# Second layer norm split between ScalarE and wide VectorE operations, with the engines' orders rewritten

### What does this kernel compute?

```python
x = x + conv3x3(_gn(x), conv_weight) + conv_bias
t = _to_tokens(x)                        # 1024 tokens x 128 channels per image
t = t + attn(_ln_t(t))                   # below
t = t + ffn(_ln_t(t))
x = _from_tokens(t, x)

def attn(x):
    xn = x / norm(x)
    sim = softmax(xn @ xn.T / 0.5, axis=-1)
    sim = sim + softmax(sim, axis=-2)
    y = x - 0.1 * (sim @ x)
    mu, var = mean(y), var(y)
    return (y - mu) / sqrt(var + 1e-6) * ln_weight + ln_bias   # "second layer norm"

def ffn(x):
    top_p, top_i = top_k(softmax(x @ router_w + router_b), 2)
    top_p = top_p / sum(top_p)
    return sum_k top_p[k] * (x @ expert_w[top_i[k]] + expert_b[top_i[k]])
```

### What does the change do?

The second norm's `(y - mu) * rs` becomes `y * rs + (-mu * rs)` in eight activations of ScalarE (`second_norm`); GpSimd forms the bias `l2nb`, VectorE the negated mean `l2nm`. `residual_norm` on VectorE keeps the product with the weight and the sum with `x1b`, each one instruction per half. The order of calls is rewritten on all five engines, and AHEAD, BEHIND go from 4, 3 to 3, 5. What each other helper computes is the same.

```diff
-AHEAD, BEHIND = 4, 3
+AHEAD, BEHIND = 3, 5
...
+                def second_norm(g, h):
+                    act.wait_ge(s_l2nb, g.n + 1)
+                    for t in of_half(h):
+                        i_ = A.activation(yv[:, t, :], yv[:, t, :], ACT.Identity,
+                                          scale=l2rs[:, t:t + 1], bias=l2nb[:, t:t + 1])
+                    i_.then_inc(s_yn, 1)
...
                 def second_scale(g):
-                    pool.wait_ge(s_l2ve, g.n + 1)
-                    pool.wait_ge(s_t1, NH * g.n)
+                    pool.wait_ge(s_l2ve, 2 * g.n + 2)
+                    pool.wait_ge(s_yn, NH * g.n)
                     inv_sqrt(l2rs[:], l2ve[:]).then_inc(s_l2rs, 1)
+                    pool.wait_ge(s_l2rs, g.n + 1)
+                    G.tensor_tensor(l2nb[:], l2nm[:], l2rs[:], ALU.mult).then_inc(s_l2nb, 1)
...
                     V.tensor_scalar(l2ve[:], l2mv[:, :, 1], ATTN_EPS, None, ALU.add).then_inc(s_l2ve, 1)
+                    dve.wait_ge(s_l2nb, g.n)
+                    V.tensor_scalar(l2nm[:], l2mv[:, :, 0], -1.0, None, ALU.mult).then_inc(s_l2ve, 1)
 
                 def residual_norm(g, h):
-                    dve.wait_ge(s_l2rs, g.n + 1)
+                    dve.wait_ge(s_yn, NH * g.n + h + 1)
+                    V.tensor_tensor(half_t(yv, h), half_t(yv, h), lnw[:].unsqueeze(1).to_broadcast([P, TPH, C]),
+                                    ALU.mult).then_inc(s_l2q, 1)
                     dve.wait_ge(s_x1b, g.n + 1)
                     dve.wait_ge(s_t1_ps, count(NH * (g.n - 2) + h + 1))
-                    for t in of_half(h):
-                        i_ = V.scalar_tensor_tensor(out=yv[:, t, :], in0=yv[:, t, :], scalar=l2mv[:, t, 0:1],
-                                                    in1=lnw[:], op0=ALU.subtract, op1=ALU.mult)
-                    i_.then_inc(s_l2q, 1)
                     dve.wait_ge(s_l2q, NH * g.n + h + 1)
-                    for t in of_half(h):
-                        i_ = V.scalar_tensor_tensor(out=t1[g.par][:, t, :], in0=yv[:, t, :], scalar=l2rs[:, t:t + 1],
-                                                    in1=x1b[g.par][:, t, :], op0=ALU.mult, op1=ALU.add)
-                    i_.then_inc(s_t1, 1)
+                    V.tensor_tensor(flat(t1[g.par], h), flat(yv, h), flat(x1b[g.par], h),
+                                    ALU.add).then_inc(s_t1, 1)
```

More of the change, by code:

```diff
@@ L148, in build @@
         l2rs = sb("l2rs", [P, T])
+        l2nm = sb("l2nm", [P, T])
+        l2nb = sb("l2nb", [P, T])
         t1 = [sb(f"t1_{p}", [P, T, C]) for p in range(2)]
@@ L257, in build @@
         s_outc = sem("s_outc")
+        s_l2nb = sem("s_l2nb")
+        s_yn = sem("s_yn")
         s_stored = [sem(f"s_stored{h}") for h in range(NH)]
@@ L315, in run @@
             def run(it):
-                next4, past2, past3 = (it.image(d) for d in (4, -2, -3))
+                next2, past3, past4, past5 = (it.image(d) for d in (2, -3, -4, -5))
                 def load(g):
@@ L338, in spread_gates @@
                                  gate_rows[g.par][e:e + 1, :].to_broadcast([P, HW])).then_inc(s_spread[e], 16)
-                if past3:
[L341 to L355, removed]
+                if past4:
+                    spread_gates(past4, 1)
+                    spread_gates(past4, 2)
+                    spread_gates(past4, 3)
+                    spread_gates(past4, 4)
+                    spread_gates(past4, 5)
+                if past5:
+                    store(past5)
+                if past4:
+                    spread_gates(past4, 6)
+                    spread_gates(past4, 7)
+                if next2:
+                    load(next2)
+                if past3:
+                    store_gates(past3)
+                    spread_gates(past3, 0)
             iterations(sp, NB, run)
@@ L368, in run @@
             def run(it):
-                next3, next2, next1, now, past1, past2, past3 = (it.image(d) for d in (3, 2, 1, 0, -1, -2, -3))
+                next3, next2, next1, now, past1, past2 = (it.image(d) for d in (3, 2, 1, 0, -1, -2))
                 if next2:
-                    reader = (s_gve, next2.n + 1)
+                    reader = (s_x1t, NH * next2.n + 1)
+                elif past1:
+                    reader = (s_zT, NH * past1.n + 2)
                 elif past2:
-                    reader = (s_lg, past2.n + 1)
+                    reader = (s_gt, 2 * NH * past2.n + 4)
                 elif next1:
@@ L379, in run @@
                     reader = (s_rb, NH * now.n + 2)
-                elif past3:
-                    reader = (s_gt, 2 * NH * past3.n + 4)
                 else:
@@ L503, in misc_gates @@
                     m.then_inc(s_gt_ps, 1)
[L505 to L518, removed]
                 if now:
@@ L521, in run @@
                 if next2:
-                    conv(next2, 1, 0, 9)
+                    misc_x1(next2, 1)
                 if next1:
                     sim(next1, 6)
[L525 to L533, removed]
+                if past2:
+                    expert(past2, 0)
                 if next1:
                     sim(next1, 7)
[L536 to L539, removed]
                 if now:
                     attend(now, 4)
+                if past2:
+                    expert_bias(past2)
                 if next1:
                     misc_rinv(next1, 0)
+                if past2:
+                    add_t1(past2, 0)
                 if now:
@@ L547, in run @@
                     misc_rinv(next1, 1)
[L548 to L553, removed]
                 if past2:
@@ L557, in run @@
                     misc_xn(next2, 0)
+                if now:
+                    attend(now, 6)
                 if past2:
-                    add_t1(past2, 0)
                     expert(past2, 2)
@@ L562, in run @@
                     misc_xn(next2, 1)
+                if now:
+                    attend(now, 7)
                 if past2:
                     add_t1(past2, 1)
-                    expert(past2, 3)
                 if past1:
@@ L568, in run @@
                 if past2:
-                    expert(past2, 4)
+                    expert(past2, 3)
+                if next3:
+                    misc_gmean(next3)
                 if next2:
@@ L572, in run @@
                 if next3:
[L573 to L576, removed]
                     misc_gvar(next3)
+                if past2:
+                    expert(past2, 4)
                 if next2:
@@ L580, in run @@
                 if next1:
-                    attend(next1, 1)
+                    attend(next1, 0)
+                if past2:
+                    expert(past2, 5)
+                if next3:
+                    conv(next3, 0, 0, 9)
                 if next2:
                     sim(next2, 2)
+                if next3:
+                    conv(next3, 0, 9, 18)
+                if past1:
+                    misc_gates(past1, 0)
+                if next2:
+                    sim(next2, 3)
+                if next1:
+                    attend(next1, 1)
+                if past1:
+                    misc_gates(past1, 1)
+                if past2:
+                    expert(past2, 6)
+                if next3:
+                    conv(next3, 0, 18, 27)
+                if past2:
+                    expert(past2, 7)
+                if next2:
+                    sim(next2, 4)
                 if next1:
@@ L586, in run @@
                 if next3:
-                    conv(next3, 0, 0, 9)
+                    conv(next3, 1, 0, 9)
+                if now:
+                    misc_z(now, 0)
                 if next2:
-                    sim(next2, 3)
+                    sim(next2, 5)
                 if next3:
-                    conv(next3, 0, 9, 18)
-                if past2:
-                    expert(past2, 5)
+                    conv(next3, 1, 9, 18)
+                if now:
+                    misc_z(now, 1)
+                if next3:
+                    conv(next3, 1, 18, 27)
+                    misc_x1(next3, 0)
             iterations(pe, NB, run)
@@ L603, in run @@
             def run(it):
-                next3, next2, next1, now, past1, past2 = (it.image(d) for d in (3, 2, 1, 0, -1, -2))
+                next3, next2, next1, now, past1, past2, past3 = (it.image(d) for d in (3, 2, 1, 0, -1, -2, -3))
                 def exp_sim(g, t):
@@ L687, in gate_exp @@
                     A.activation(ge[:], gd[:], ACT.Exp).then_inc(s_ge, 1)
+                def second_norm(g, h):
[4 more added lines that the diff above has]
+                    i_.then_inc(s_yn, 1)
+                if past2:
+                    gate_copy(past2, 0)
+                if next1:
+                    unit_tokens(next1)
+                if past2:
+                    gate_copy(past2, 1)
+                if now:
+                    exp_s(now, 3)
+                if next1:
+                    exp_sim(next1, 3)
+                if past3:
```

(233 more changed lines are left out.)

### What does the profiler show before the change?

One profiled execution on the slowest core, in us unless ns is written; L12 is line 12 of the kernel. 1 busy time (PEld: TensorE's weight loads), 2 busy tenths in 40 slices (PEclk: granted clock), 3 DMA queues, 4 the chain that ended last, 5 costly groups with the idle time before them and its releaser, 6 DMA issues. The chain is left out here.

```text
span 2109.5 us, 35088 instructions
## 1 busy us (share of the span) xinstructions
PE 1996.2 (95%) x10624; PEld 1517.7 (72%) x10624; DVE 1722.2 (82%) x5062; ACT 1121.4 (53%) x2305; POOL 398.1 (19%) x327
## 2 busy tenths in 40 slices
PE   3688999999999999999999999999999999999877
PEld 2577777777777777777777777777777777777543
DVE  2267888888889888889888888988888898888874
ACT  1456565555555555555655556565555556555430
POOL 1112212222120222212021212212121211222110
PEclk9799999999999999999999999999999999999988
DMA  1000222222322122222211232222122222212234
GB/s 58 11 11 11 81 81 71 69 93 101 101 91 84 67 68 92 100 101 90 80 71 64 96 100 100 91 80 72 61 100 100 93 91 83 76 52 90 91 112 169
DMA packets 52837, 171.59 MB, mean 81 GB/s; under 512 B 6608, under 2 KB 7144, under 8 KB 52712
## 3 DMA queue, kind: packets, MB, share of 16 engines
q1 hardware_dynamic: 52712, 170.30, 23.8%
HBM read 152.45 MB, written 17.83 MB: 81 GB/s over the span
## 5 line engine op out<-in xcount | busy, mean ns | idle before, releaser
L413 PEld LDWEIGHTS ps_att<-u,s 128*128 128x128 f32 x4096 | 489.9, 193 | 36.6 <-issue 25.6
L413 PE MATMUL ps_att<-u,s 128*128 128x128 f32 x4096 | 507.0, 277 | 1.5 <-DVE s L939 1.5
L422 PE MATMUL ps_ffn<-zg,ew 128*128 128x512 f32 x1024 | 494.6, 607 | 9.0 <-DVE zg L1028 8.9
L609 ACT ACTIVATE es<-ps_sim 128x1024 f32<-128x1024 f32 x256 | 261.4, 1021 | 303.0 <-PE ps_sim L391 302.8
L1028 DVE TENSOR_TENSOR zg<-zT,gb 128x1024 f32<-128x1024 f32 x256 | 309.3, 1219 | 84.9 <-DMA gb<-gate_rows 64.8
L615 ACT ACTIVATE fx<-s 128x1024 f32<-128x1024 f32 x256 | 269.1, 1052 | 136.6 <-DVE s L932 134.6
L932 DVE TENSOR_TENSOR s<-es,rbc 128x1024 f32<-128x1024 f32 x256 | 311.4, 1228 | 34.0 <-ACT rbc L621 31.8
L939 DVE SCALAR_TENSOR_TENSOR s<-fx,ci,s 128x1024 f32<-128x1024 f32 x256 | 328.9, 1285 | 9.1
L422 PEld LDWEIGHTS ps_ffn<-zg,ew 128*128 128x128 f32 x1024 | 183.1, 194 | 147.5 <-issue 129.8
L401 PE MATMUL ps_conv<-gnhi,cwhi 128*128 128x512 f32 x576 | 255.9, 444 | 6.8 <-DVE gnlo L891 5.7
L401 PE MATMUL ps_conv<-gnlo,cwhi 128*128 128x512 f32 x576 | 235.2, 408 | 0.0
(11 more groups left out here) (103 smaller groups left out, 2619.3 us busy)
## 6 DMA issues: line engine op xcount, KB each, us to landing
gb<-gate_rows SPq DMA_DIRECT2D x256, 512.0 KB, 3.8
xc<-x SPq DMA_DIRECT2D x32, 512.0 KB, 4.7
out<-outc SPq DMA_DIRECT2D x64, 256.0 KB, 4.8
gate_rows<-grow SPq DMA_DIRECT2D x32, 32.0 KB
es<-conv_w SPq DMA_DIRECT2D x1, 576.0 KB
ew<-expert_w SPq DMA_DIRECT2D x1, 512.0 KB
ident<-identity SPq DMA_DIRECT2D x1, 64.0 KB
gmat<-group_mean SPq DMA_DIRECT2D x1, 64.0 KB
```

Source lines behind the costliest of these rows:

```text
L413: m = mm(tile(ps_att, t), tile(s1[k % RING], t), u[g.par][:, k, :], start=(k == 0 and t % TPH == 0), stop=(k == T - 1), skip_group_check=True)
L422: m = mm(half(ps_ffn, h), ew[:, e, :], half(zg[e % ZG_RING], h), start=(e == 0), stop=(e == E - 1), skip_group_check=True)
L609: A.activation(es[:, t, :], ps_sim[:], ACT.Exp, scale=INV_TEMP, accum_out=rsum[g.par][:, t:t + 1]).then_inc(s_e_tile, 1)
```

### How fast was the old version?

| what | value |
|---|---|
| median of 3 runs | 2109.62 us (2108.24 to 2113.11) |
| the profiled execution | 2111.65 us, span 2109.5 us, mean granted clock 0.977 |
| PE busy | 1996.2 us (95%), 10624 matmuls |
| DVE (VectorE) busy | 1722.2 us (82%), 5062 instructions |
| ACT (ScalarE) busy | 1121.4 us (53%), 2305 instructions |
| POOL (GpSimd) busy | 398.1 us (19%), 327 instructions |

### Did it help?

Change in run time: +3.1%.

The changed kernel takes 2176.66 us (median of 4 runs, 2175.56 to 2177.18) against 2110.55 us before (4 runs): ratio 1.0311, 95% interval 1.0297 to 1.0325. It is 66 us slower; 2103 us with a range up to 2122 us had been forecast.

A forecast was written before the change was run, and what follows sets the result against it. The prediction took TensorE to bound the kernel where the change acts: 2109.6 us, minus 8 for idle time removed, plus 2 for the drain, gives 2103.6; it predicted 2103 us, 8 in 10 between 2085 and 2122.

The forecast's parts named there:

- the new order removes half of TensorE's idle time: Steady part: at most TensorE's idle 0.57 us per image, some 16 us, could go; half taken as gained, minus 8 us.
- The wait for the logits' reader: Steady part: TensorE's largest named wait, the group mean's matmul, 7.5 us over 17 images, at a place the new order changes.
- turn-taking of the one `ps_misc` bank: Bank handed round in a new order: if 0.5 us more idle per image, about 2120 us; slower by over 0.2%: 0.23.
- The relief of VectorE by 2.7 us per image: Second norm: sixteen VectorE instructions (5.5 us) give way to four wide ones (2.7 us); relief about 85 us over the run.
- ScalarE's 0.40 us per activation: Second norm on ScalarE: eight added activations at 0.40 us each, 3.2 us per image, for which ScalarE has room.
- Nearly all of the relief is off the path: Steady part: TensorE's work stays, so VectorE's relief can at most remove TensorE's idle 0.57 us per image.
- The drain grows by 2 us through the longer norm chain: End of run: per half, 2.8 us of VectorE become 1.6 ScalarE plus 1.4 VectorE, with a GpSimd product, two handoffs; plus 2 us.

### Why was the prediction wrong?

- **The main cause of the slowdown: one ScalarE copy in the wrong place of the new order.** The gates (the experts' weights per token) reach VectorE by a DMA that stores them in DRAM and by others that spread the rows over the partitions. The store waits for four ScalarE copies. The changed order puts the fourth behind a copy that waits for the eighth expert, 5.1 us after it could run. The gate rows then reach VectorE so late that it waits 6.8 us per image for them (1.4 before). The softmax tiles that VectorE makes next are late, and so is the ScalarE copy behind them that frees the PSUM bank `ps_misc` of the third norm's transposes (`zT`). TensorE, which needs the bank, idles 2.7 us per image where it idled 0.6, and an image takes 2.6 us longer, 71 us over 27 images; what is not idle time lies in TensorE's busy time, at a mean granted clock of 0.99 against 1.00. With this one call moved forward the kernel takes 2082.8 us instead of 2176.7. With the same call moved back in the kernel before, that kernel goes from 2112.7 to 2350.4 us. The new orders with the old norm take 2183.5 us, so the norm is not what slows it.

- **The step that failed: the new order removes half of TensorE's idle time, minus 8 us.** The forecast of 2103 us rests on this term. It was argued from a bound (TensorE had only 0.6 us of idle time per image to give) and from TensorE's own list of waits, where the gates did not appear; new waits were to take no more than the other half. In fact the new order added 2.1 us of idle time per image. What was at risk was the slack on other engines' paths, which no list of TensorE's waits shows. The row to read was VectorE's wait for the gate rows, 24.4 us over 17 images before (1.4 each): the store comes just in time, so a copy 5.2 us later made this wait 5.4 us longer, and in the kernel before one 6.9 us later made it 6.9 us longer. The wait for the logits' reader, which the prediction had named, did vanish from TensorE's steady waits, as foreseen; it was worth 0.4 us per image.

- **The rival to the slow side: turn-taking of the one `ps_misc` bank, 0.5 us per image, 2120 us.** The direction was right: the places where TensorE stood waiting are turns at this bank (for `zT` 1.8 us per image, for the copies of the inverse sums 0.5, for the convolution's residual `x1c` 0.4). The size was off by four (2.1 us more per image), and the reason given, the distance between turns in TensorE's order, was not the cause: with TensorE's order kept and only the gate copy moved, TensorE's idle time is back at 0.5 us per image. ScalarE and VectorE came late to the turns. When the second copy of `zT` was moved ahead and the gates left late, the wait only changed its name (`x1c`, 2.7 us per image) and the time was 2195.7 us.

- **The relief of VectorE by 2.7 us per image.** Too large. The sum took means of 345 to 347 ns; instructions in a row overlap in the profile, and the busy column gives 145.6 us for all 512, 4.6 us per image. The new ones take 87.3 us, 2.7 per image, so the relief is 1.8 us per image, and VectorE's total falls by 61 us, not 85. ScalarE's 0.40 us per activation was estimated rightly from the similar one: 104.9 us for 256 is 0.41 us, 3.3 us per image.

- **Nearly all of the relief is off the path.** In the changed kernel this nearly holds: with the old norm it takes 2183.5 us and with the new one 2176.7. With the gate copy in its right place it does not hold: the split is then worth 33 us (2116.0 to 2082.8), as VectorE is late for softmax tiles without it. In the orders of before, with the one placing of the activations that was tried, the split cost 28 us (2113.4 to 2141.6). So the split is worth from 33 us gained to 28 us lost with the order around it, and the prediction had taken it as one number.

- **The drain grows by 2 us through the longer norm chain.** The number is near, by luck. In the profiled executions, from the 28th store of the gates to the end, the changed kernel takes 217.2 us, 3.4 more than before. But with the same new orders and the old norm this part takes 222.7 us, so there the split shortens it by 5.5 us and the orders lengthen it by 8.9. With the new norm in the old orders it takes 223.6 us, 9.8 more.

### What carries over to other kernels?

In a software pipeline over several engines, look for every semaphore that a DMA waits for and ask which in-order queue fires the last increment, and behind what: here a copy that the DMA does not read, standing 5.1 us late in its queue, cost 94 us of 2177. A store that waits for the copies it reads alone was not tried. When an order is rewritten, look also at the waits for DMA of engines off the bounding one, and ask what hangs behind them. Such a wait is a place to look and no proof of a loss: in the fastest kernel here VectorE stands 3.1 us per image before the same multiplication, more than the 2.0 us before, and TensorE loses nothing. And try an arithmetic change and a reordering apart and together: neither the new order (2183.5 us) nor the new norm (2141.6 us) helped alone, while both with one call moved gave 2082.8 us.

### What did the runs show of the hardware that was not expected?

ScalarE ran its instructions in the order given: in the changed kernel the last gate copy, whose source was ready at 1051 us, ran at 1057.01, behind another's wait. The Trainium skill, "PSUM — Partial Sum Buffer", section "Engine vs sequencer instructions", has the queues of ScalarE, VectorE and GpSimd as "strict FIFO"; by that rule, the trace agrees.

The granted clock answers to pauses that look small. In the changed kernel with the second copy of `zT` moved ahead and the gates left late (2195.7 us), TensorE paused 2.49 us before 1016.72 (stretches of 2 us: us, busy times, clock, DMA share):

```profile
1014.00:1016.00 2.00, 0.23 (x3) 0.04 (x1) 1.96 (x4) 1.05 (x3) 0.00 (x0) 1.00 0.22 41
1016.00:1018.00 2.00, 1.28 (x7) 1.15 (x8) 2.00 (x4) 0.59 (x1) 0.00 (x0) 0.87 0.61 221
1018.00:1020.00 2.00, 2.00 (x6) 1.47 (x5) 1.90 (x8) 0.24 (x1) 0.00 (x0) 0.50 0.63 139
1020.00:1022.00 2.00, 2.00 (x5) 0.79 (x4) 1.72 (x12) 0.87 (x2) 0.20 (x1) 0.77 0.98 307
1022.00:1024.00 2.00, 2.00 (x14) 1.75 (x13) 1.51 (x5) 0.42 (x1) 2.00 (x2) 1.00 0.21 78
```

The clock fell to 0.50, 1.2 GHz of 2.4, after the pause, and was back at 1.00 after 1022 us. It fell after each of that kernel's sixteen pauses from 520 to 1560 us (2.25 to 3.19 us). In the changed kernel itself the clock fell so after four of its sixteen steady pauses for `zT` (those of 1.88, 1.95, 2.05 and 2.10 us) and stayed at 1.00 after the other twelve, among them one of 2.00 and one of 2.33 us, so the length of the pause alone does not decide it. After the one of 2.05 us (it ended at 1070.56), and after the one of 2.33 us:

```profile
1072.00:1074.00 2.00, 2.00 (x12) 2.00 (x11) 2.00 (x3) 0.22 (x1) 0.00 (x0) 0.50 0.58 229
...
1456.91 0.63 PE L446 MATMUL ps_misc<-ident,x1c 128*128 128x128 f32 x4 [2.33 <-ACT zT L643]
1458.00:1460.00 2.00, 1.44 (x13) 1.25 (x13) 2.00 (x3) 0.29 (x1) 0.00 (x0) 1.00 0.47 195
```

The mean clock from 520 to 1560 us was 1.00 before, 0.99 in the changed kernel, 0.97 with the copy of `zT` ahead and 0.95 in the kernel before with the gate copy moved back. A wait then costs more than its own length: the changed kernel and the one with the copy of `zT` ahead have the same idle time of TensorE, 2.7 us per image, but its busy time for the same matmuls is 61.7 and 62.4 us per image. The Trainium skill, "TensorE: Matmul & The Clock Gate", section "What's actually happening", has two states, 1.2 and 2.4 GHz, set by how busy TensorE has been recently; the stretches above at 0.50 and 1.00 agree, those between hold a change.

In the changed kernel with the gate copy moved forward (2082.8 us), VectorE stood idle before its first `zg` for 36.8 us in 8 of 17 images with no releaser shown, up to 4.8 us, once per pass of the loop, which holds two images. `zg` is the first instruction of the loop's body on VectorE in the new order; in the order of before the like idle time before a `zg` was 10.4 us in 8. It was not the spread of the gates: in one such image the first spreads went out from 1018.10 us and landed within 5.9 us, and `zg` started at 1025.13. The cause stays open.
